# Making the gate half of every second inner token tile ahead of its turn, in an attention and mixture-of-experts block on one core

## Chip, cores, metric

One core of a Trainium2 chip runs the whole kernel. The metric is the device time in microseconds of one execution. All data is float32, apart from small one-hot tables in bf16.

## What is computed

`x` is 4096 tokens of 256. An attention part is followed by a routed feed-forward part; the change touches the second only.

```python
def _moe_linear(x, router_w, expert_w):        # 8 experts, top 2
    vals, idx = jax.lax.top_k(x @ router_w.T, K)
    probs = jax.nn.softmax(vals, axis=-1)
    combine = einsum(probs, one_hot(idx))
    for e in range(n_exp):
        out = out + combine[:, e:e + 1] * (x @ expert_w[e].T)
...
x = x + attention(_layernorm(x))
g = _moe_linear(xn, router_gate, w_gate)       # 256 -> 1024, xn = _layernorm(x)
u = _moe_linear(xn, router_up, w_up)           # 256 -> 1024
inter = jax.nn.silu(g) * u
x = x + _moe_linear(inter, router_down, w_down)  # 1024 -> 256
```

The third router looks at `inter`, so the third matrix's routing can only be made when `inter` is.

## The kernel before

**Steps.** The tokens are sorted by expert for each of the three matrices, into 71 row tiles of 128 rows. A step `g` is one row tile: its rows are fetched by an indirect DMA (`gather_rows`), transposed by TensorE (`turn`, line 1137), multiplied by the expert's slab of weights (`product`, line 1163), copied out of PSUM by ScalarE and VectorE (lines 864 and 1706) and stored in DRAM in sorted order (line 875). Steps 0 to 38 are the gate matrix for the first half of the tokens, 39 to 77 the up matrix for it, 78 to 109 gate and 110 to 141 up for the second half, and 142 to 212 the down matrix (`s` = 0 to 70). A down step reads rows of 1024 instead of 256 and scatters its result of 256 by an indirect DMA (line 678). Program order on TensorE is `turn(g + 1)`, then `product(g)`. Rows are gathered seven steps ahead for gate and up, three ahead for down (`AHEAD`).

**Inner token tiles.** There are 32 tiles `t` of 128 tokens. For each, `gather_products` (line 672) fetches four pieces of 512 KB from the sorted results: the token's two gate rows and its two up rows, into one of two sets of buffers `in4[t % 2]`, once tile `t - 2` is made (`c_done`). `inner` on ScalarE (lines 882, 883, 885) scales the first gate row, scales the first up row and takes the Silu; `inner_part` on VectorE (1713, 1716, 1723) adds the second gate row, adds the second up row and multiplies. The tile is stored, transposed by TensorE in the middle of a product (`turn_inner`, line 1174), copied (894) and multiplied by the third router (`inner_logits`, line 1181), and VectorE picks the two best experts. Two tables give the step beside which this stands:

```python
INNER_A = {85 + 11 * t // 4: t for t in range(HT)}      # tiles 0..15, steps 85..126
INNER_DOWN = {3 + t: HT + t for t in range(HT)}         # tiles 16..31, down steps 3..18
```

**Routing of the third matrix.** `DOWN_A`, the first half's, runs on VectorE in steps 127 to 138 and opens the down steps. `DOWN_B`, the rest's, runs on VectorE after down step 19, with `ranks` and four `add_to_table` on TensorE in steps 19 and 22 to 24. Down step 25 (`SURE`) is the first whose rows and expert depend on it. In the steps of `WHOLE_DOWN` VectorE is spared its copies.

**GpSimd's queue** is one program in order: gathers of rows, gathers of products, scatters. At the turn to the down matrix it waits for `DOWN_A`, gathers the gate rows of tiles 16 and 17, then the rows of down steps 0 to 2; when step 141's product is stored it gathers the up rows of tiles 16 and 17, then further rows. SyncE loads weights as expert slabs come free. `x_sb` holds the attention part's result, which is added to the output from down step 46 on; before that nothing reads it once the normalised rows are stored (step 1).

## Time and profile before

| what | us |
|---|---|
| median of 3 runs | 1367.29 |
| the three runs | 1364.98, 1367.29, 1370.79 |
| profiled execution, device time | 1364.14 |
| its span | 1362.2 |
| TensorE busy in the span | 1252.1 (92%) |
| VectorE, ScalarE, GpSimd busy | 597.0, 464.0, 449.4 |

Every view below is of that execution. A timeline row gives the start, the length, engine and line, output and inputs, and in brackets how long the engine was idle before it and what ended that. TensorE's granted clock is given as a share of its full 2.4 GHz; 0.5 would be 1.2 GHz throughout.

### The profile page before, as it was taken

The numbers are of one execution on the slowest core, as the hardware profiler recorded it, in microseconds if no ns is written. First come the engines' busy times: TensorE is split into PE (matmuls) and PEld (weight loads), VectorE is DVE, ScalarE is ACT, GpSimd is POOL, SyncE is SP. The second block draws the span as 40 slices with busy tenths as digits, with TensorE's granted clock in tenths as the row PEclk, the third lists the DMA queues.
The fourth block names the chain that finished last, engine by engine and source line by source line (L and its number), as shares of the span: only waits on it lengthen the run. The fifth ranks groups of instructions, "written<-read, shape, count | busy, mean of one in ns | idle before, by whom it ended". The sixth has DMA issues, their size and how long they took to land.

```text
span 1362.2 us, 18680 instructions
## 1 busy us (share of the span) xinstructions
PE 1252.1 (92%) x5412; PEld 813.9 (60%) x5412; DVE 597.0 (44%) x1550; ACT 464.0 (34%) x818; POOL 449.4 (33%) x451
## 2 busy tenths in 40 slices
PE   4999999997999999999998999995888897999992
PEld 2445547885544444444554555543777786888882
DVE  6355334568475462111444445361465662113323
ACT  2333431332322223222454555321555531223322
POOL 2000010112222222222644445203677624444440
PEclk9999999998999999999999999998899997999996
DMA  7222274442964469554999999756899934475545
GB/s 219 93 93 92 97 273 171 166 172 71 322 230 178 174 233 341 206 181 175 405 419 419 398 412 410 268 201 237 311 384 389 368 106 149 147 275 168 186 153 199
DMA packets 95314, 323.27 MB, mean 237 GB/s; under 512 B 13792, under 2 KB 26976, under 8 KB 86016
## 3 DMA queue, kind: packets, MB, share of 16 engines
q0 software_dynamic: 38880, 132.28, 27.5%
q1 hardware_dynamic: 25376, 93.02, 18.5%
q10 hardware_dynamic: 30976, 96.90, 18.0%
q8 instruction: 49, 0.80, 0.2%
q14 instruction: 33, 0.27, 0.1%
HBM read 196.45 MB, written 125.70 MB: 236 GB/s over the span
## 4 chain that ended last, share of the span: by engine, by line
PE 73%; DMA 9%; DVE 6%; POOL 5%; issue 4%; ACT 3%; ACTq 0%; SPq 0%; DVEq 0%; POOLq 0%
PE bank L1163 43%; PE bank L1137 6%; DMA arena<-sorted,pos_up 4%; PE bank L983 4%; PE bank L977 4%; POOL arena L672 3%; PE bank L1049 3%; PE bank L1038 2%; PE bank L1035 2%; PE bank L1005 2%; DMA sorted<-arena 2%; PE bank L1181 2%; DVE arena L1713 2%; ACT arena L882 1%; PE bank L971 1%
## 5 line engine op out<-in xcount | busy, mean ns | idle before, releaser
L1163 PE MATMUL bank<-arena 128*128 x2272 | 781.5, 490 | 1.2 <-issue 0.8
L1163 PEld LDWEIGHTS bank<-arena 128*128 128x128 f32 x2272 | 417.3, 192 | 226.5 <-issue 200.7
L661 POOL DMA_INDIRECT arena<-x_d,ids x142 | 140.7, 991 | 285.1 <-PE bank L1137 226.9
L1706 DVE COPY arena<-bank 128x512 f32<-128x512 f32 x142 | 98.1, 691 | 292.4 <-PE bank L1163 239.6
L864 ACT ACTIVATE arena<-bank 128x512 f32<-128x512 f32 x142 | 84.6, 596 | 328.6 <-PE bank L1163 300.6
L1137 PE MATMUL bank<-ident,arena 128*128 128x128 f32 x852 | 133.8, 281 | 31.6 <-issue 15.2
L1137 PEld LDWEIGHTS bank<-ident,arena 128*128 128x128 f32 x852 | 107.8, 148 | 89.8 <-issue 72.1
L843 ACT ACTIVATE arena<-bank 128x256 f32<-128x256 f32 (+1 forms) x213 | 96.7, 454 | 91.3 <-PE bank L1137 89.8
L678 POOL DMA_INDIRECT y_d<-arena,slots x71 | 75.3, 1061 | 130.9 <-ACT arena L858 123.9
L1774 DVE COPY arena<-bank 128x512 f32<-128x512 f32 x66 | 45.6, 691 | 164.5 <-PE bank L1137 163.7
L672 POOL DMA_INDIRECT arena<-sorted,pos_gate x64 | 60.5, 945 | 122.4 <-DVE arena L1723 70.3
L655 POOL DMA_INDIRECT arena<-inter_d,ids x71 | 68.7, 967 | 39.9 <-issue 21.0
L672 POOL DMA_INDIRECT arena<-sorted,pos_up x64 | 66.1, 1033 | 40.1 <-DMA sorted<-arena 20.8
L858 ACT ACTIVATE arena<-bank 128x256 f32<-128x256 f32 x71 | 27.0, 381 | 146.3 <-PE bank L1163 140.0
L1713 DVE SCALAR_TENSOR_TENSOR arena<-arena,comb_gate 128x1024 f32<-128x1024 f32 x32 | 41.2, 1287 | 67.4 <-ACT arena L882 67.4
L1181 PEld LDWEIGHTS bank<-rd_sb,arena 128*128 128x128 f32 x512 | 62.2, 192 | 8.8 <-ACT arena L894 4.2
L1174 PE MATMUL bank<-ident,arena 128*128 128x128 f32 x256 | 35.8, 284 | 27.9 <-DVE lg L1728 19.1
L983 PE MATMUL bank<-arena 128*128 128x512 f32 x128 | 58.2, 608 | 2.6 <-DVE arena L1347 2.6
L1181 PE MATMUL bank<-rd_sb,arena 128*128 128x8 f32 x512 | 59.1, 251 | 0.0
L1049 PE MATMUL bank<-arena 128*128 128x256 f32 x256 | 57.4, 382 | 1.6 <-DVE arena L1390 1.6
L631 POOL TENSOR_SCALAR arena<-arena,gamma_col,beta_col 128x512 f32<-128x512 f32 x8 | 10.2, 1280 | 144.8 <-ACT arena L771 144.8
L639 POOL TENSOR_TENSOR arena<-arena 128x1024 f32<-128x1024 f32 x8 | 18.9, 2370 | 113.6 <-ACT arena L798 113.6
(224 smaller groups left out, 1213.1 us busy)
## 6 DMA issues: line engine op xcount, KB each, us to landing
sorted<-arena ACTq DMA_DIRECT2D x142, 512.0 KB, 4.5
arena<-in_w_gate SPq DMA_DIRECT2D x16, 1024.0 KB, 7.3
arena<-in_w_up SPq DMA_DIRECT2D x16, 1024.0 KB, 8.5
inter_d<-arena ACTq DMA_DIRECT2D x32, 512.0 KB, 6.9
gate_d<-arena SPq DMA_DIRECT2D x8, 1024.0 KB, 3.9
v_d<-arena SPq DMA_DIRECT2D x8, 1024.0 KB, 3.9
arena<-gate_d SPq DMA_DIRECT2D x8, 1024.0 KB, 4.9
arena<-v_d SPq DMA_DIRECT2D x8, 1024.0 KB, 6.9
```

The costliest lines, as they stand in the source:

```text
L655: pool.indirect_dma_start(rows_down[b], None, inter_d[0:known, :], indexed(ids[r][:, s:s + 1]))\
L661: pool.indirect_dma_start(rows_in[b], None, x2_d[0:known, :], indexed(ids[r][:, s:s + 1]))\
L672: pool.indirect_dma_start(in4[t % 2][k], None, sorted_d[r][0:known, :], indexed(at)).then_inc(c_got[t % 2].sem, 16)
L678: pool.indirect_dma_start(y_d[:, :], indexed(slots[:, s:s + 1]), y_down[s % OUT_SLOTS], None)\
L843: ins = act.activation(rows_t[g % 2][:, 0:w], bank[2 * (g % 2)][:, 0:w], ACT.Copy)
L864: ins = act.activation(y[:, 0:512], bank[4 + 2 * (g % 2)][:, :], ACT.Copy)
L983: ins = pe.matmul(bank[5 + s % 2][:, :], nt_s[b][:, k, s * P:(s + 1) * P], wh_sb[:, k, 0:HID], start=(k == 0), stop=(k == KD - 1))
L1049: ins = pe.matmul(bank[4 + h][:, (s % 2) * D:(s % 2 + 1) * D], gated[c][:, s * P:(s + 1) * P], wo_sb[:, c, :], start=(c == 0), stop=(c == ...
L1137: ins = pe.transpose(bank[2 * (g % 2) + k // 4][:, (k % 4) * P:(k % 4 + 1) * P], rows[:, k * P:(k + 1) * P], ident[:, :])
L1163: ins = pe.matmul(bank[4 + 2 * (g % 2) + h][:, 0:w], rows_t[g % 2][:, k * P:(k + 1) * P], w_sb_all[:, ds(slab * SLAB + (k * width + h * w) ...
L1181: ins = pe.matmul(bank[first][:, 0:E], inter_t[:, k * P:(k + 1) * P], rd_sb[:, k, :], start=(k == 0), stop=(k == KI - 1))
L1706: dve.tensor_copy(y_s[g % Y_SLOTS][:, 512:1024], bank[5 + 2 * (g % 2)][:, :])\
```

## The change

Of the even tiles, the gate half is made apart and earlier. `gather_gate_early(n)` fetches the two gate rows of tile `t = 2n` three steps before step `EARLY_H`; ScalarE scales one of them (`early_scaled`), VectorE adds the other (`early_part`), ScalarE takes the Silu two steps later (`early_silu`). The result waits in one of eight slots `h_of`, which are the 32 KB a partition of `x_sb`. So `x_sb` is stored in DRAM (`x1_d`, 4 MB) in the first steps and read back after tile 31. For the even tiles the in-turn part fetches and scales the up rows only. The arithmetic is the same.

The tables move: tiles 0 to 15 stand at steps 85 to 122, one each 2.5 steps instead of 2.75, `DOWN_A` begins at step 123, tiles 16 to 31 stand at down steps 2 to 17, and `DOWN_B` has its `ranks` in step 18 and its table in steps 20 to 22. The weights' exponentials move from step 44 to step 30. At the turn to the down matrix the rows of down steps 0 and 1 come first, and rows go four steps ahead.

```diff
-INNER_A = {85 + 11 * t // 4: t for t in range(HT)}
+INNER_A = {85 + 5 * t // 2: t for t in range(HT)}
+HELD_H = 8
+EARLY_H = {44 + 4 * n: n for n in range(HELD_H)}
+EARLY_H.update({113 + 3 * n: HELD_H + n for n in range(HELD_H)})
+def early(t):
+    return t % 2 == 0
+def got_inner(t):
+    return sum(16 * (2 if early(k) else 4) for k in range(t % 2, t + 1, 2))
-INNER_DOWN = {3 + t: HT + t for t in range(HT)}
+INNER_DOWN = {2 + t: HT + t for t in range(HT)}
-WHOLE_DOWN = range(21, 26)
+WHOLE_DOWN = range(20, 26)
...
-        AHEAD = 3
+        AHEAD_DOWN = 4
...
+            sp.dma_start(x1_d[:, :], x_flat).then_inc(x1_stored.sem, 16)
...
+            sp.wait_ge(c_done.sem, T)
+            sp.dma_start(x_flat, x1_d[:, :]).then_inc(x1_back.sem, 16)
...
+            def gather_gate_early(n):
+                t = 2 * n
+                if n == 0:
+                    pool.wait_ge(x1_stored.sem, 16)
+                    pool.wait_ge(x2_ready.sem, x2_ready.after(M - 1))
+                if n >= 2:
+                    pool.wait_ge(h_g.sem, n - 2 + 1)
+                if n >= HELD_H:
+                    pool.wait_ge(c_done.sem, t - HT + 1)
+                known = (FIRST if t < HT else NT) * P
+                for k, into in enumerate((h_of[n % HELD_H], second_y[n // HELD_H][n % 2])):
+                    pool.indirect_dma_start(into, None, sorted_d[GATE][0:known, :],
+                                            indexed(pos["gate"][:, t, k:k + 1])).then_inc(h_got[n % 2].sem, 16)
             def gather_products(t, ks=range(4)):
-                if t >= 2 and ks[0] == 0:
+                if early(t):
+                    ks = [k for k in ks if k >= 2]
+                if t >= 2 and (ks[0] == 0 or early(t)):
                     pool.wait_ge(c_done.sem, t - 2 + 1)
...
+                if g + 3 in EARLY_H:
+                    n = EARLY_H[g + 3]
+                    if n % HELD_H == 0:
+                        products_stored(AT[GATE, (FIRST, NT)[n // HELD_H] - 1])
+                    gather_gate_early(n)
...
-            for t in range(2):
-                gather_products(HT + t, range(2))
-            for s in range(AHEAD):
+            for s in range(2):
+                gather_rows(DOWN.base + s)
+            gather_products(HT + 1, range(2))
+            for s in range(2, AHEAD_DOWN):
                 gather_rows(DOWN.base + s)
             products_stored(DOWN.base - 1)
-            for t in range(2):
-                gather_products(HT + t, range(2, 4))
-            for s in range(NT):
+            gather_products(HT)
+            gather_rows(DOWN.base + AHEAD_DOWN)
+            gather_products(HT + 1, range(2, 4))
+            for s in range(1, NT):
...
             def inner(t):
                 b = t % 2
-                act.wait_ge(c_got[b].sem, 64 * (t // 2 + 1))
+                act.wait_ge(c_got[b].sem, got_inner(t))
                 gate_0, up_0 = in4[b][0], in4[b][2]
+                if early(t):
+                    act.activation(up_0, up_0, ACT.Copy, scale=comb["up"][:, 0, t:t + 1]).then_inc(c_z0.sem, 1)
+                    return
...
+            def early_scaled(n):
+                act.wait_ge(h_got[n % 2].sem, 32 * (n // 2 + 1))
+                h = h_of[n % HELD_H]
+                act.activation(h, h, ACT.Copy, scale=comb["gate"][:, 0, 2 * n:2 * n + 1]).then_inc(h_y0.sem, 1)
+            def early_silu(n):
+                act.wait_ge(h_g.sem, n + 1)
+                h = h_of[n % HELD_H]
+                act.activation(h, h, ACT.Silu).then_inc(h_made.sem, 1)
...
-                beside(g, s, INNER_DOWN, 5)
-                if s == 19:
+                if s in (21, 22):
+                    product(g, lambda: add_to_table(DOWN_B, 2 * (s - 21), 7, 0))
+                else:
+                    beside(g, s, INNER_DOWN, 5)
+                if s == 18:
                     ranks(DOWN_B, 5, 0)
+                if s == 20:
+                    open_table(DOWN_B, 7, 0)
+                if s == 21:
+                    add_to_table(DOWN_B, 1, 7, 0)
                 if s == 22:
-                    open_table(DOWN_B, 7, 0)
-                    add_to_table(DOWN_B, 0, 7, 0)
-                if s == 23:
-                    add_to_table(DOWN_B, 1, 7, 0)
-                    add_to_table(DOWN_B, 2, 7, 0)
-                if s == 24:
                     add_to_table(DOWN_B, 3, 7, 0)
...
+                if early(t):
+                    dve.wait_ge(h_made.sem, t // 2 + 1)
...
+            def early_part(n):
+                t, h = 2 * n, h_of[n % HELD_H]
+                dve.wait_ge(h_y0.sem, n + 1)
+                dve.scalar_tensor_tensor(out=h, in0=second_y[n // HELD_H][n % 2], scalar=comb["gate"][:, 1, t:t + 1],
+                                         in1=h, op0=ALU.mult, op1=ALU.add).then_inc(h_g.sem, 1)
...
+                if g - 1 in EARLY_H:
+                    early_part(EARLY_H[g - 1])
```

Where the instructions of GpSimd stand at the turn from the up to the down matrix, behind the last row gather of step 141. `pos_gate` and `pos_up` rows are product gathers, `inter_d,ids2` rows are row gathers of down steps. Before:

```order
L672 DMA arena<-sorted0,pos_gate 128x1024 [waits c_stored0,y_stored1,c_stored1,y_stored0,c_done,y_stored2,routed]
L672 DMA arena<-sorted0,pos_gate 128x1024
L672 DMA arena<-sorted0,pos_gate 128x1024 [waits c_done]
L672 DMA arena<-sorted0,pos_gate 128x1024
L655 DMA arena<-inter_d,ids2 128x1024 x2
L655 DMA arena<-inter_d,ids2 128x1024 [waits turned_mm]
L672 DMA arena<-sorted1,pos_up 128x1024 [waits y_stored0,y_stored2,y_stored1]
L672 DMA arena<-sorted1,pos_up 128x1024 x3
L655 DMA arena<-inter_d,ids2 128x1024
L655 DMA arena<-inter_d,ids2 128x1024 [waits turned_mm]
```

and now:

```order
L681 DMA arena<-inter_d,ids2 128x1024 [waits y_stored1,c_stored0,y_stored0,c_stored1,y_stored2,routed]
L681 DMA arena<-inter_d,ids2 128x1024
L715 DMA arena<-sorted0,pos_gate 128x1024 [waits c_done]
L715 DMA arena<-sorted0,pos_gate 128x1024
L681 DMA arena<-inter_d,ids2 128x1024 [waits turned_mm]
L681 DMA arena<-inter_d,ids2 128x1024
L715 DMA arena<-sorted1,pos_up 128x1024 [waits y_stored0,c_done,y_stored2,y_stored1]
L715 DMA arena<-sorted1,pos_up 128x1024
L681 DMA arena<-inter_d,ids2 128x1024 [waits turned_mm]
L715 DMA arena<-sorted1,pos_up 128x1024 x2
```

The rows of down steps 0 and 1 moved ahead of all product gathers, the gate rows of tile 16 are gone from here, those of tile 17 stand between steps 1 and 2, and the rows of step 4 stand between the up rows of tile 16 and of tile 17.

ScalarE at the end of step 113 and in step 114, from the copy of product 113 to that of product 114; `comb_gate` rows are the scaling of gate rows, `comb_up` rows that of up rows. Before:

```order
L864 ACTIVATE arena<-bank6 128x512 [waits y_stored2,y_mm]
L875 DMA sorted1<-arena 128x1024 [waits out_half,y_ready]
L843 ACTIVATE arena<-bank2 128x256 [waits y_mm,turned_mm]
L882 ACTIVATE arena<-arena,comb_gate 128x1024 [waits c_got1]
L883 ACTIVATE arena<-arena,comb_up 128x1024
L885 ACTIVATE arena<-arena 128x1024 [waits c_g]
L864 ACTIVATE arena<-bank4 128x512 [waits y_stored0,y_mm]
```

and now:

```order
L914 ACTIVATE arena<-bank6 128x512 [waits y_stored2,y_mm]
L925 DMA sorted1<-arena 128x1024 [waits out_half,y_ready]
L943 ACTIVATE x_sb<-x_sb,comb_gate 128x1024 [waits h_got0]
L893 ACTIVATE arena<-bank2 128x256 [waits y_mm,turned_mm]
L933 ACTIVATE arena<-arena,comb_up 128x1024 [waits c_got0]
L914 ACTIVATE arena<-bank4 128x512 [waits y_stored0,y_mm]
```

A scaling of an early tile (`x_sb`, tile 16) with its wait for `h_got0` now stands at the end of step 113, ahead of the copy that TensorE needs for step 115 (`bank2`), and its Silu comes at step 115; the in-turn tile behind it scales the up rows only.

## Rows read from the trace of the kernel before

**Rows 1.** Windows; busy us of each engine, PEclk, DMA share, GB/s:
```profile
500.00:661.00 161.00, 161.00 (x448) 74.68 (x445) 33.92 (x58) 43.31 (x94) 48.16 (x51) 1.00 0.68 243
661.00:803.00 142.00, 134.09 (x537) 75.02 (x535) 66.31 (x121) 70.86 (x111) 67.92 (x70) 0.99 1.02 413
923.50:966.90 43.40, 24.71 (x106) 19.13 (x106) 8.27 (x10) 8.25 (x13) 14.05 (x14) 0.76 0.67 240
966.90:1094.50 127.60, 108.38 (x722) 97.45 (x720) 75.61 (x145) 76.28 (x105) 91.76 (x86) 0.99 0.97 370
```

**Rows 2.** Timeline of PE, 919 to 964: start us, us, instruction, [idle before]:
```profile
919.93 3.60 PE L1163 MATMUL bank<-arena 128*128 x8
931.59 1.94 PE L1137 MATMUL bank<-ident,arena 128*128 128x128 f32 x8 [8.06 <-issue]
933.32 5.66 PE L1163 MATMUL bank<-arena 128*128 x8
...
940.61 3.72 PE L1163 MATMUL bank<-arena 128*128 x16 [0.76 <-issue]
...
958.52 1.97 PE L1137 MATMUL bank<-ident,arena 128*128 128x128 f32 x8 [9.87 <-DMA arena<-inter_d,ids]
960.29 4.15 PE L1163 MATMUL bank<-arena 128*128 x16
```

**Rows 3.** Timeline of POOL, first gather of the second matrix's rows after the turn:
```profile
947.75 0.94 POOL L672 DMA_INDIRECT arena<-sorted,pos_up  x1 [20.84 <-DMA sorted<-arena]
```

**Rows 4.** Timeline of PE, one inner token tile in the third matrix's steps:
```profile
982.80 1.06 PE L1174 MATMUL bank<-ident,arena 128*128 128x128 f32 x8 [1.60 <-DVE lg L1728]
```

**Rows 5.** Waits between 966 and 1096: us, times, longest:
```profile
PE bank L1174 <- DVE lg L1728: 19.1, 13, 3.2
```

**Rows 6.** Timeline of POOL, 983 to 990, the same tile's four gathers:
```profile
983.74 0.96 POOL L672 DMA_INDIRECT arena<-sorted,pos_gate  x1 [0.30 <-issue]
...
987.49 1.52 POOL L672 DMA_INDIRECT arena<-sorted,pos_up  x1 [0.30 <-issue]
```

**Rows 7.** Timeline of DVE, 981 to 1000:
```profile
981.35 1.23 DVE L1723 TENSOR_TENSOR arena<-arena 128x1024 f32<-128x1024 f32 x1
...
997.10 1.28 DVE L1716 SCALAR_TENSOR_TENSOR arena<-arena,comb_up 128x1024 f32<-128x1024 f32 x1
998.42 1.23 DVE L1723 TENSOR_TENSOR arena<-arena 128x1024 f32<-128x1024 f32 x1
```

**Rows 8.** Timeline of ACT, 994 to 998:
```profile
994.72 1.15 ACT L882 ACTIVATE arena<-arena,comb_gate 128x1024 f32<-128x1024 f32 x1 [1.65 <-DMA arena<-sorted,pos_up]
```

**Rows 9.** Line 672 between 966 and 1096, from issue to landing:
```profile
DMA to landing us min/median/max: 5.4/6.7/8.3
```

**Rows 10.** DMA issues 650 to 860: KB each, median us to landing:
```profile
sorted<-arena ACTq DMA_DIRECT2D x44, 512.0 KB, 8.1
...
arena<-sorted,pos_up POOLq DMA_INDIRECT x30, 13.7
```

**Rows 11.** Timeline of PE, 1125 to 1145:
```profile
1125.87 0.50 PE L1089 MATMUL bank<-arena 128*128 128x92 bf16 x8
1133.53 1.94 PE L1137 MATMUL bank<-ident,arena 128*128 128x128 f32 x8 [7.16 <-issue]
1136.67 1.97 PE L1137 MATMUL bank<-ident,arena 128*128 128x128 f32 x8 [1.21 <-DMA arena<-inter_d,ids]
1138.43 5.51 PE L1163 MATMUL bank<-arena 128*128 x16
```

**Rows 12.** Timeline of DVE, 1103 to 1117:
```profile
1103.83 0.42 DVE L1511 COPY ranks_in<-bank 128x256 f32<-128x256 f32 x1 [2.12 <-PE bank L1076]
...
1113.24 0.54 DVE L1631 TENSOR_TENSOR arena<-arena,slot_start 128x368 bf16<-128x368 bf16 x1
...
1115.76 0.54 DVE L1631 TENSOR_TENSOR arena<-arena,slot_start 128x368 bf16<-128x368 bf16 x1
```

**Rows 13.** Timeline of POOL at 1128:
```profile
1128.59 1.54 POOL L655 DMA_INDIRECT arena<-inter_d,ids  x1 [18.54 <-DVE slots L1657]
```

54 lines of the change are left out of this document (36 added, 18 removed).

## The prediction

> **What bounds the kernel now.** I read the windows first. TensorE is busy 92% of the span, so a gain can only come from its idle stretches and from stretches at a lower clock; the rest is work that the change doesn't touch. The windows [rows 1] show where these lie: between 661 and 803 (the first inner tiles) TensorE lacks 7.9 us with the DMA share at 1.02; between 923.5 and 966.9 (the turn to the down matrix) it lacks 18.7 us and its clock falls to 0.76; between 966.9 and 1094.5 (the inner tiles of the down steps) it lacks 19.2 us with a DMA share of 0.97. The PE timeline adds the wait for the second routing at 1125 to 1137 [rows 11]. From 500 to 661 TensorE is never idle and the DMA share is 0.68 [rows 1].
>
> Then I read what ends each. At the turn, two waits for rows: 8.06 us before step 142's turn and 9.87 us before step 145's, each followed by slow instructions [rows 2]. In the down steps it is 19.1 us of `turn_inner` waiting for VectorE [rows 5]. The row names a small VectorE copy, but what comes late is the product of line 1723, which ends at 981.35 + 1.23 = 982.58 in the example; TensorE starts at 982.80 [rows 4, 7]. That is a loop over two tiles of one buffer set: tile made at 982.58, first gather 983.74, fourth gather 987.49 [rows 6], ScalarE starts at 994.72 when the gather has landed [rows 8], tile made at 998.42 + 1.23 = 999.65 [rows 7]. The loop takes 17.07 us for two tiles, 8.5 us each, and 127.6 us for 15 tiles [rows 1] is 8.51 each. TensorE alone needs 108.4 / 15 = 7.2 each [rows 1]. So the down steps with inner tiles are bound by the gather and its chain.
>
> **The turn to the down matrix, first wait.** `DOWN_A` is closed four steps earlier before step 142's turn, and rows of down steps 0 and 1 are the first gathers behind it. Four steps are 4 x 3.7 us, more than the 8.06 us that was lacking. It removes 8.06, the 0.76 behind it, and the slow instructions: the transposes took 1.94 instead of 1.04 to 1.07 and the product 5.66 instead of 3.60 [rows 2], together 8.06 + 0.76 + 0.9 + 2.06 = **11.8 us**. The clock was at its lower level (1.2 GHz) there, after the idle stretch; without the idle stretch it stays at 2.4.
>
> **Second wait.** The rows of steps 2 and 3 no longer wait for the store of product 141, so the 9.87 us go. What is late next is tile 16, which now stands at down step 2. Its up rows need that store. Product 141 ended at 933.32 + 5.66 = 938.98, and the gather behind its store began at 947.75 [rows 2, 3]: 8.8 us. From the end of product 141: second up gather issued at 8.8 + 1.25 = 10.0; landed at least 5.4 later [rows 9], 15.4; then one scaling of 1.15 [rows 8], one addition of 1.28 and the product of 1.23 [rows 7], 3.6 in all, made at 19.0. TensorE gets to the middle of step 144 after two and a half products and three turns, 2.5 x 3.6 + 3 x 0.85 = 11.5. So a new wait of 7.5 us takes the old one's place, and I add 1.0 for slow instructions behind it (the old one had 0.9 + 0.5 [rows 2]). Old: 9.87 + 0.93 + 0.53 = 11.3. Gain **2.8 us**. Bounds: if the gathers land after 8.3 [rows 9] the gain is -0.1; if the store lands 3 us sooner since nothing is slow before it, 5.8.
>
> **Inner tiles of the down steps.** Per pair of tiles one gate pair of gathers is gone: 1.05 of some 6.6 MB (eight product gathers, two row gathers and two stores of 0.52 MB, and two scatters), 16%. The even tile needs one scaling, not two and a Silu. The odd tile keeps four gathers and the same chain, in the same buffers: made, 1.2 to the first gather, 3.75 to the fourth, landing, 4.93 of chain (994.72 to 999.65). Only the landing can shrink. It was 987.49 to 994.72 = 7.2 in the example with a full DMA; I take 5.5, by the smallest of the stage, 5.4 [rows 9], as the share falls under 1. Loop 1.2 + 3.75 + 5.5 + 4.93 = 15.4, say 15.5. Tiles 17 to 31 are seven such pairs, 7 x (17.0 - 15.5) = **10.6 us**. Bounds: 0 if the landing stays, and 7 x (17.0 - 14.3) = 19 if TensorE's own 7.15 a tile becomes the limit.
>
> The Trainium skill, "DMA: Bandwidth & Descriptors", section "Anatomy of one DMA", says that one transfer from GpSimd's queue takes about 2.0 us and its bytes at 436 GB/s. For 512 KB this is an estimate of 3.2 us, under every landing of this stage [rows 9], which had other transfers beside them; by it the loop would be 13.1 us and TensorE the limit, the second rival below.
>
> **Second routing.** The four `add_to_table` stand at down steps 21 and 22 and `ranks` one step earlier, so the table closes about 19 us after `ranks`, where it closed 1126.4 - 1103.8 = 22.6 us after it [rows 11, 12]. VectorE allows it: its second one-hot is done at 1116.30, 12.5 us after `ranks` and 2.5 us after the first [rows 12], and two more are done at 17.5 to 18. The gather goes out 2.2 us behind the table (1126.4 to 1128.59 [rows 11, 13]) and its rows were used 4.9 us later, at 1133.53. That makes 19 + 7.1 = 26.1 us after `ranks`, while TensorE has six steps of 4.35 and the table's 1.5, 27.6 us, to do. The wait is hidden with 1.5 us to spare. It removes 7.16 + 1.21 idle and 0.9 + 0.9 + 1.9 of slow instructions (1.94, 1.97 and 5.51 against 1.04, 1.04 and 3.62) [rows 11]: **12.1 us**. If the cover fails by a whole product it is 8. The read-back of `x_sb` starts at tile 31, into an almost idle stretch, and is done before that gather.
>
> **First half's inner tiles.** Eight tiles fetch 1.05 MB less, but 16 tiles now take 37 steps, not 41, and the early gathers of tiles 16 to 24 fall into steps 110 to 122 on top. GpSimd, the bound queue here, now waits at step 110 for the store of product 109 (8.1 us median landing), then issues two early gathers and the two of tile 12, which land 13.7 us later when the queues are full [rows 10]. ScalarE wants the first at step 113, three steps of 3.7 us and one inner tile of 2.7 (7.2 less a product and a turn) after product 110, at 14 us. Queued behind ScalarE's wait are the copy for step 115, tile 12's scaling and the copy of product 114: TensorE stands. With half-full queues I make it 8 + 1 + 9 - 14 = 4 us, and with full ones 9 to 11. Against it stand the 7.9 us that the early part loses now [rows 1], with a load that falls by a tenth. I take **+2 us**, between +7 and -10.
>
> **What is only added.** In steps 44 to 74 ScalarE gets 2.2 us and VectorE 1.3 us each fourth step of 14.6 us, where they are busy 43.3 and 33.9 of 161 us; the gathers and the 4 MB store meet a DMA share of 0.68 [rows 1]. In steps 114 to 135 the early additions of 1.3 us meet `DOWN_A`'s work on VectorE, whose one-hots alone take 2.5 us a step [rows 12] beside its copy, in a step of 3.7. I charge **-1 us** in all, between 0 and -5. If that cover were gone each early tile would cost its full step of lateness (last rival).
>
> **Sum.** 11.8 + 2.8 + 10.6 + 12.1 + 2 - 1 = 38.3 us. From the profiled execution's own 1364.1 this is 1325.8. That execution was 3.2 us faster than the median of the three runs, so from the median it is 1329.0. I give 1328.
>
> **Rivals.** (1) *The landing doesn't shrink.* Gathers come from one queue at 1.25 us each and 0.52 MB, which alone is 420 GB/s, so fewer of them may leave each as slow. Against it: the share was 0.97 over the whole stage. The loop stays 17.0, the middle gains nothing: 38.3 - 10.6 - 2 = 25.7, time 1341. (2) *TensorE becomes the limit in the down steps.* 8.6 us more: 1319. For it speaks that the landings spread from 5.4 to 8.3 [rows 9], so that they hang on the load; against it, that none was under 5.4. The Trainium skill's rule above is on its side. (3) *The denser middle stalls.* Steps 85 to 122 lose 10 us more instead of gaining 2: 1340. For it speaks a share of 1.02 there already [rows 1]. (4) *The second routing is as late as before*, because VectorE's one-hots miss their place in step 22: 1340. (5) *Slower than before.* ScalarE takes its queue in order, and each of the 16 early scalings waits for a landing. If GpSimd's lead of three steps, 11 us, is less than issue and a full queue's landing, 1.25 + 13.7 = 15.0 [rows 10], each costs TensorE up to 3.7 us: 59 us, time 1328 + 59 = 1387. It decides from 38.3 / 16 = 2.4 us each. Against it: GpSimd runs about two more steps ahead outside the inner tiles, and the first eight gathers meet a share of 0.68.
>
> **How the numbers follow.** Forecast 0.61; (1) 0.16; (2) 0.09; (3) 0.07; (4) 0.03; (5) 0.04. The forecast's own bounds are 1320 to 1337. To leave out no more than 2 in 10 the range takes in (1), (2) and (3), and some of their sums: 1314 to 1347. A measurement of this kernel can tell some 0.5%, 7 us, from no change. All cases but (5) are faster by more than that; mixtures of (1), (3) and (4) reach 1355, and I give 0.03 to no change: faster 0.93, slower 0.04.
>
> **What would show it.** No wait before the turn of step 142 and the clock at full level there; one wait of some 7 us in the middle of down step 2 (`turn_inner`), ended by VectorE's last multiplication of tile 16, and none before step 145's turn. Then two tiles per 15.5 us, with long waits at odd tiles only and a landing of 5.5 us. No idle stretch before down step 25. In steps 113 to 115 a wait of ScalarE for a gather of `sorted` into `x_sb`, and TensorE behind it. It would be wrong if the odd loop stays at 17 us, or if waits of ScalarE for such gathers appear at other early steps.

## The result and the profile after

The changed kernel takes **1351.5 us** (median of 11 runs, 1346.3 to 1358.6), against 1365.3 of the kernel before in 11 runs beside them: ratio 0.990, 95% interval 0.987 to 0.993. It is 1% faster, a small step but clear of the scatter of the runs: 13.8 us between the medians and 17.9 us between the two profiled executions (1364.14 and 1346.25, the latter the fastest of its eleven runs; span 1362.2 and 1344.5). The forecast was 1328, its range 1314 to 1347: the sign was right, and less than half of the 38.3 us came.

Line numbers of after: `product` 1230, `turn` 1204, `turn_inner` 1241, ScalarE's copy of a turned tile 893, product gathers 715, row gathers of down steps 681, `inner` 935, 936 and 938 (933 for even tiles), `inner_part` 1782, 1785 and 1795, early tiles 702, 943 and 948.

The spans of the two profiles can be laid side by side between fixed places of the work. Tile 15 stands four plain steps earlier and tiles 16 to 31 one down step earlier than before; these shifts are taken out here (3.655 us for a plain step and 4.33 us for a down step).

| stretch | predicted gain, us | measured gain, us |
|---|---|---|
| start to the first product (untouched) | 0 | 1.7 |
| first product to tile 0 (what is only added) | -1 | -5.9 |
| tiles 0 to 15 | 2 | 1.3 |
| tile 15 to tile 16 (the turn: 11.8 + 2.8) | 14.6 | 14.2 |
| tile 16 to tile 31 (inner tiles of the down steps) | 10.6 | -4.6 |
| tile 31 to the last product (second routing) | 12.1 | 10.8 |
| last product to the end | 0 | 0.2 |
| sum | 38.3 | 17.7 |

Two rows hold nearly the whole shortfall of 20.6 us: 15.2 in the down steps, 4.9 ahead of tile 0.

Windows of after (columns as in [rows 1]), of the same four stretches, the third and fourth shifted with the program:

```profile
500.00:661.00 161.00, 157.38 (x424) 72.45 (x424) 40.03 (x55) 55.03 (x103) 60.87 (x65) 0.99 0.78 282
661.00:803.00 142.00, 141.52 (x588) 81.37 (x587) 66.81 (x130) 65.31 (x108) 58.76 (x63) 1.00 1.00 394
909.00:944.00 35.00, 33.70 (x127) 20.65 (x128) 8.19 (x13) 8.82 (x19) 8.39 (x9) 1.00 0.75 258
944.00:1075.50 131.50, 107.40 (x672) 97.25 (x671) 66.37 (x136) 58.65 (x87) 82.89 (x77) 0.91 0.88 314
```

TensorE lacks 3.6 us where it lacked nothing, next to nothing from 661 to 803, 1.3 us at the turn instead of 18.7, and 24.1 us in the down steps with inner tiles, where it lacked 19.2 (6.8 of the 24.1 are tile 16's wait), although the DMA share fell from 0.97 to 0.88.

**The turn.** Timeline of PE of after:

```profile
928.56 3.60 PE L1230 MATMUL bank<-arena 128*128 x8
...
933.80 3.72 PE L1230 MATMUL bank<-arena 128*128 x16 [0.76 <-issue]
...
951.26 1.97 PE L1241 MATMUL bank<-ident,arena 128*128 128x128 f32 x8 [6.82 <-DVE arena L1795]
953.02 3.43 PE L1230 MATMUL bank<-arena 128*128 x8
...
958.91 1.89 PE L1230 MATMUL bank<-arena 128*128 x8
```

and timeline of POOL, the first row gather and the first up gather there:

```profile
909.69 0.94 POOL L681 DMA_INDIRECT arena<-inter_d,ids  x1 [12.55 <-DVE slots L1725]
...
940.79 0.94 POOL L715 DMA_INDIRECT arena<-sorted,pos_up  x1 [13.91 <-DMA sorted<-arena]
```

Both waits for rows of [rows 2] are gone, and the one of tile 16 stands in their place: 6.82 us, ended by VectorE's multiplication of the tile. Behind it `turn_inner` took 1.97 us instead of 1.04, and the half product after it 3.43 us instead of 1.89, with a granted clock of 0.52 from 951.2 to 956.4: 2.5 us of slowness. The working said 7.5 + 1.0. The 0.76 us before product 142, which the working counted as removed, is still there (933.80). From the end of product 141, 928.56 + 3.60 = 932.16, the up gather goes out after 8.6 us (8.8 in the working, from [rows 2, 3]) and TensorE takes up the tile after 19.1 (19.0).

**The second routing.** Timeline of PE, down steps 25 and 26:

```profile
1119.61 1.04 PE L1204 MATMUL bank<-ident,arena 128*128 128x128 f32 x8
1121.77 1.09 PE L1204 MATMUL bank<-ident,arena 128*128 128x128 f32 x8 [1.12 <-DMA arena<-inter_d,ids]
```

The 7.16 us of [rows 11] are gone; the 1.21 us behind them stay as 1.12.

**Inner tiles of the down steps.** Waits between 944 and 1075 (us, times, longest), to be read against [rows 5]:

```profile
PE bank L1241 <- DVE lg L1806: 17.2, 5, 5.6
ACT arena L935 <- DMA arena<-sorted,pos_up: 16.2, 5, 5.4
```

The waits are fewer and longer. Timeline of PE of three tiles:

```profile
977.50 1.06 PE L1241 MATMUL bank<-ident,arena 128*128 128x128 f32 x8 [2.82 <-DVE lg L1806]
...
984.48 1.04 PE L1241 MATMUL bank<-ident,arena 128*128 128x128 f32 x8
...
995.40 1.94 PE L1241 MATMUL bank<-ident,arena 128*128 128x128 f32 x8 [3.82 <-DVE lg L1806]
```

Only odd tiles wait, as forecast. But these two come 17.9 us apart, and the loop takes 17.5 us on average (122.8 us for tiles 17 to 31; 120.4 before), not 15.5. The loop in its parts, POOL, ACT and DVE ([rows 6 to 8] of before):

```profile
978.46 0.96 POOL L715 DMA_INDIRECT arena<-sorted,pos_gate  x1 [0.31 <-issue]
...
980.97 1.88 POOL L715 DMA_INDIRECT arena<-sorted,pos_up  x1 [0.30 <-issue]
983.16 0.95 POOL L715 DMA_INDIRECT arena<-sorted,pos_up  x1 [0.30 <-issue]
```

```profile
990.26 1.15 ACT L935 ACTIVATE arena<-arena,comb_gate 128x1024 f32<-128x1024 f32 x1 [3.63 <-DMA arena<-sorted,pos_up]
```

```profile
976.06 1.22 DVE L1795 TENSOR_TENSOR arena<-arena 128x1024 f32<-128x1024 f32 x1
...
993.96 1.22 DVE L1795 TENSOR_TENSOR arena<-arena 128x1024 f32<-128x1024 f32 x1
```

Tile made at 977.28; first gather 1.2 later, fourth 4.7 after that (3.75 predicted; one issue took 1.88 us instead of 0.94), ScalarE starts 7.1 after the fourth (5.5 predicted, 7.2 before), chain 4.9. Sum 17.9. Line 715 as a whole:

```profile
DMA to landing us min/median/max: 4.5/5.3/8.9
```

The median did fall, from 6.7 [rows 9] to 5.3. The transfer that the loop waits for, the fourth of a burst, did not. Over the seven odd tiles from 19 to 31 the first gather landed 4.8 us after its issue in the mean (6.2 before), the fourth 7.3 us (7.3 before; 6.3 to 8.9 now, 6.5 to 8.3 before), and the fourth was issued 4.2 us after the first (3.75 before). With 1.2 to the first gather and 4.9 of chain that is 17.6 us a loop.

Windows of one loop show what the lower DMA share is made of (columns as before; the DMA share is the last but one):

```profile
959.00:976.50 17.50, 15.68 (x105) 14.21 (x103) 8.41 (x20) 8.50 (x13) 10.55 (x11) 1.00 0.94 339
976.50:978.50 2.00, 0.99 (x9) 1.03 (x10) 1.53 (x8) 0.18 (x1) 1.69 (x2) 1.00 0.35 133
978.50:994.00 15.50, 13.08 (x89) 11.87 (x87) 7.11 (x13) 7.50 (x12) 9.46 (x9) 0.99 0.93 343
994.00:996.30 2.30, 0.90 (x5) 0.93 (x6) 1.87 (x7) 0.58 (x2) 1.68 (x1) 0.50 0.19 77
```

The DMA engines are nearly as full as before while the odd tile's rows come in (0.93 and 0.94, against 0.97 over the stage before), and fall idle when its last arithmetic is done and nothing more may be fetched. The lower share is a hole between bursts, not a thinner stream.

**What is only added.** Around step 46, timeline of PE, then of ACT:

```profile
528.95 5.37 PE L1230 MATMUL bank<-arena 128*128 x8 [2.99 <-ACT arena L893]
```

```profile
525.27 0.60 ACT L914 ACTIVATE arena<-bank 128x512 f32<-128x512 f32 x1 [5.79 <-DMA sorted<-arena]
...
525.89 1.28 ACT L948 ACT_TABLE_LOAD   x1
...
527.18 1.06 ACT L948 ACTIVATE x_sb<-x_sb 128x1024 f32<-128x1024 f32 x1
528.14 0.36 ACT L893 ACTIVATE arena<-bank 128x256 f32<-128x256 f32 x1
```

ScalarE waited 5.79 us for the landing of a product's store, then loaded a table and took the early Silu ahead of the copy that TensorE needed; the product behind it took 5.37 us instead of 3.60. DMA issues 500 to 560 of after (KB each, median us to landing):

```profile
sorted<-arena ACTq DMA_DIRECT2D x16, 512.0 KB, 7.4
...
arena<-x_d,ids POOLq DMA_INDIRECT x16, 8.3
```

Before, the two were 5.2 and 5.5 us. The early gathers fell on the seven loads of weights by SyncE in that stretch, which the share of 0.68 over 161 us had hidden. The 3.0 us have two parts that this trace doesn't separate: the store that landed late, and the 2.3 us of table load and Silu ahead of the copy.

**The collision at step 110.** Timelines of POOL, ACT and PE:

```profile
796.19 0.94 POOL L702 DMA_INDIRECT x_sb<-sorted,pos_gate  x1 [13.81 <-issue]
```

```profile
813.04 1.15 ACT L933 ACTIVATE arena<-arena,comb_up 128x1024 f32<-128x1024 f32 x1 [5.39 <-DMA arena<-sorted,pos_up]
```

```profile
816.82 1.97 PE L1241 MATMUL bank<-ident,arena 128*128 128x128 f32 x8 [5.53 <-DVE arena L1795]
```

The collision is there, with 5.5 us for the forecast 4, but ScalarE waits for the rows of tile 12, behind the early ones in the queue, and not for the early ones.

### The profile page after: what moved, and what is told of

The parts are those of the page before. It is cut to its first block, busy times and chain, and to the rows that moved or that the text cites. A ratio compares the mean times of both kernels' runs of the same rounds, so it can differ in the third digit from the quotient of the medians.

```text
span 1344.5 us, 18701 instructions
## 1 busy us (share of the span) xinstructions
PE 1250.9 (93%) x5412; PEld 817.1 (61%) x5412; DVE 595.7 (44%) x1549; ACT 462.5 (34%) x819; POOL 447.9 (33%) x451
## 4 chain that ended last, share of the span: by engine, by line
PE 76%; DMA 10%; DVE 6%; POOL 3%; ACT 2%; issue 2%; ACTq 0%; DVEq 0%; POOLq 0%; SPq 0%
PE bank L1230 45%; DMA arena<-sorted,pos_up 6%; PE bank L1204 6%; PE bank L1050 4%; PE bank L1044 4%; PE bank L1116 3%; DMA sorted<-arena 3%; PE bank L1248 2%; PE bank L1105 2%; PE bank L1102 2%; PE bank L1072 2%; POOL arena L715 2%; PE bank L1241 2%; PE bank L1038 1%; PE bank L1025 1%
## 5 line engine op out<-in xcount | busy, mean ns | idle before, releaser
L687 POOL DMA_INDIRECT arena<-x_d,ids x142 | 137.7, 970 | 238.4 <-PE bank L1204 177.5
L1204 PEld LDWEIGHTS bank<-ident,arena 128*128 128x128 f32 x852 | 105.1, 145 | 63.6 <-issue 56.5
L1241 PE MATMUL bank<-ident,arena 128*128 128x128 f32 x256 | 37.8, 296 | 32.0 <-DVE lg L1806 17.2
L1241 PEld LDWEIGHTS bank<-ident,arena 128*128 128x128 f32 x256 | 31.5, 152 | 47.0 <-DVE arena L1795 43.0
L1785 DVE SCALAR_TENSOR_TENSOR arena<-arena,comb_up 128x1024 f32<-128x1024 f32 x32 | 41.0, 1281 | 41.1 <-ACT arena L933 41.1
L1050 PE MATMUL bank<-arena 128*128 128x512 f32 x128 | 56.5, 593 | 1.8 <-DVE arena L1415 1.8
L1044 PE MATMUL bank<-arena 128*128 128x512 f32 x128 | 57.1, 599 | 0.0
```

The source lines that it names most:

```text
L687: pool.indirect_dma_start(rows_in[b], None, x2_d[0:known, :], indexed(ids[r][:, s:s + 1]))\
L1044: ins = pe.matmul(bank[3 + c % 2][:, :], wh_sb[:, k, HID + c * P:HID + (c + 1) * P], nt_s[b][:, k, :], start=(k == 0), stop=(k == KD - 1))
L1050: ins = pe.matmul(bank[5 + s % 2][:, :], nt_s[b][:, k, s * P:(s + 1) * P], wh_sb[:, k, 0:HID], start=(k == 0), stop=(k == KD - 1))
L1204: ins = pe.transpose(bank[2 * (g % 2) + k // 4][:, (k % 4) * P:(k % 4 + 1) * P], rows[:, k * P:(k + 1) * P], ident[:, :])
L1241: ins = pe.transpose(bank[first + 2 * (k // 4)][:, (k % 4) * P:(k % 4 + 1) * P], inter[t % 2][:, k * P:(k + 1) * P], ident[:, :])
```

## The experiments

All ratios are to the kernel before, run beside each. The last three columns are from the one profiled execution of each kernel; a loop is two inner tiles, tiles 17 to 31 divided by seven.

| kernel | median us | ratio, 95% | first product to tile 0 | tiles 0 to 15 | loop in down steps |
|---|---|---|---|---|---|
| before | 1365.3 | | 327.1 | 201.5 (4 steps more) | 17.2 |
| after | 1351.5 | 0.987 to 0.993 | 333.1 | 185.6 | 17.5 |
| e1 no tile made apart | 1341.1 | 0.981 to 0.987 | 327.6 | 191.7 | 16.7 |
| e2 first half only | 1339.2 | 0.979 to 0.985 | 334.7 | 176.9 | 18.0 |
| e3 second half only | 1365.9 | 0.999 to 1.004 | 329.0 | 203.6 | 17.5 |
| e4 first series later | 1347.3 | 0.986 to 0.993 | 329.2 | 186.6 | 17.6 |
| e5 in-turn gathers first | 1347.6 | 0.984 to 0.990 | 338.4 | 184.9 | 17.6 |
| e9 two sets | 1330.1 | 0.972 to 0.978 | 333.0 | 186.8 | 14.6 |
| e10 two sets, e4, e5 | 1321.8 | 0.967 to 0.971 | 326.7 | 183.8 | 14.4 |
| e11 second series later | 1344.1 | 0.982 to 0.987 | 335.9 | 177.9 | 17.7 |
| e12 two sets, both later | 1320.0 | 0.965 to 0.970 | 334.8 | 176.9 | 15.0 |
| e13 e12, store of `x` paced | 1318.6 | 0.964 to 0.968 | 326.2 | 178.1 | 15.0 |
| e7 no even up rows, one run | 1358.4 | | 334.8 | 186.5 | 18.4 |
| e8 two of four odd gathers, one run | 1329.3 | | 337.8 | 185.8 | 14.2 |

One execution scatters, and the table shows by how much, since several kernels have the same instructions in a stretch. Up to tile 0 that holds for after, e2, e5, e7, e8, e9 and e11: 333.0 to 338.4 us. For tiles 0 to 15 it holds for after, e7, e8 and e9: 185.6 to 186.8 us. For the loop it holds for after, e4, e5 and e11: 17.5 to 17.7 us.

### Which part of the change does what: e1, e2, e3

e1 keeps all moves (tables, gathers at the turn, routing), and makes no tile apart, with no store of `x`; e2 and e3 make apart the first or the second half's even tiles alone.

```diff
 def early(t):
-    return t % 2 == 0
+    return False                      # e1; its EARLY_H is empty
+    return t % 2 == 0 and t < HT      # e2
+    return t % 2 == 0 and t >= HT     # e3
```

> All moves of the change kept (inner tiles each 2.5 steps, down tiles from step 2, first rows ahead at the turn, four ahead, second routing earlier), but no half is made apart: every tile gathers four pieces, x stays where it was. Theory A (the moves carry the gain and the halves made apart give back what they bring): the turn and the second routing keep their 14 and 11 us, the steps 44 to 84 are as before (5.9 us less than in the changed kernel), the inner tiles in steps 85 to 122 lose some 10 to 20 us more since they need 447 GB/s; in the down steps 16 tiles take 8.5 us each as before (127.6 us from the first to the last). Time 1345 to 1360. Rival B (the halves made apart are what makes the denser places possible): steps 85 to 122 stall by over 25 us, time 1370 or more.

> Only the even tiles of the first half are made apart (steps 44 to 74), those of the second half are not. If the stall of 5.5 + 1.1 us in steps 113 to 118 comes from the early gathers of the second half and the wait ahead of them, it is gone: tile 12's transposes come without a wait. If it comes from the weights of the third matrix, it stays. Down tiles: 15 intervals of 8.5 us = 127.6 if the halves bring nothing there (theory A), and over 132.2 if they bring something. Time by A: about the changed kernel's 1351.5 less 7 for the stall, less 4.6: 1340. By the rival 1352 or more.

> Only the even tiles of the second half are made apart (steps 113 to 134). Steps 44 to 84 then carry no early gathers, only the store of x: from product 0 to tile 0's transposes 327 us as before, where the changed kernel takes 333, if the early halves cost those 5.9 us; 333 if the store of x does. Steps 85 to 122 get all four pieces for each tile at the denser spacing: by the sum of bytes (447 GB/s against 412) they lose 10 to 15 us more than in the changed kernel.

The moves alone give 1341.1, 23 us under before and 10 us under the whole change. So the part that names the change costs 10 us net, and the moves pay for all of the gain. By medians that cost lies in the second half's early tiles: they make it 12.3 us slower where the first half is made apart too (after against e2) and 24.8 us slower where it isn't (e3 against e1). The first half's early tiles gain 14.4 us beside the second half's (after against e3) and 1.9 us without them (e2 against e1), which the scatter of four runs each can't tell from nothing.

e2 gains 14.8 us in tiles 0 to 15 against e1 and loses 7.2 ahead of tile 0 and 9.2 in tiles 17 to 31, which it doesn't touch: that loop differs between e1 (16.7) and e2 (18.0) with the same gathers; the cause stays open.

e3 is as slow as before: its tiles 0 to 15 take 203.6 us with an unthinned stream and eight early tiles on top, with one wait of 8.7 us at tile 12 in its trace; its down loop, 17.5, lies between those of e1 and e2, which gather all four pieces of every tile there. Making the second half apart thus brought nothing in the down steps that the scatter lets one see, and cost steps 110 to 122.

Two of the expectations missed: e1 came out below the 1345 to 1360 of theory A, since its tiles 0 to 15 took 6.1 us more than after's and not 10 to 20 more, and e3 took 18.0 us more there instead of 10 to 15.

### The two stalls one by one: e4, e5

```diff
-EARLY_H = {44 + 4 * n: n for n in range(HELD_H)}
+EARLY_H = {56 + 3 * n: n for n in range(HELD_H)}      # e4
```

e5 leaves the table alone and puts the block `if g + 3 in EARLY_H` behind `gather_products(INNER_A[g] + 2)`, so that in a step with both the in-turn tile is fetched first.

> The changed kernel, with the first eight halves at steps 56, 59 .. 77 instead of 44, 48 .. 72: behind the eight loads of weights that fill the queues from 491 to 547 us. If the wait of 3.0 us before product 52 and its slow product come from stores that land late beside these loads (ScalarE waited 5.8 us for one), they are gone: from product 0 to tile 0's transposes 328 us instead of 333, time 5 us under the changed kernel, 1346. If they come from ScalarE's work alone (table load, Silu ahead of the copy for the next step), a wait of 2 to 3 us stands at step 58 instead.

> The changed kernel, with GpSimd's early gathers of a step behind its in-turn gathers of that step, not ahead of them. At step 110 tile 12's up rows no longer stand behind the wait for product 109's store (13.8 us of idle GpSimd) and two early gathers. If that wait is what made tile 12 late, its 5.5 us wait of TensorE and the slow instructions behind it go; ScalarE may then wait for the early rows of tile 16 at step 113 instead (1 to 3 us). Time 4 to 7 us under the changed kernel. If the full queues alone make tile 12 late, the wait stays at 4 to 6 us.

e4: 3.8 us less ahead of tile 0, no wait of 2 to 3 us at step 58. Alone this would be within the scatter of that stretch, but the traces agree: between 500 and 562 us TensorE waits 2.3 to 5.9 us in the seven kernels with the early tiles at step 44, 1.2, 0.4, 0 and 0 us in the four with them at step 56 (e4, e10, e12, e13), and not at all in before, e1 and e3, which have none there. So the early tiles beside the loads of weights are the cause. ScalarE still waits up to 4.9 us for stores in e4's trace at that place, so a late store alone isn't enough. The median is 4.2 us under after's, but the intervals of the two ratios overlap, so that this gain in time is not shown.

e5: the wait of 5.5 us becomes four of 1.5 to 2.4 us, tiles 0 to 15 take 184.9 instead of 185.6. The order in GpSimd's queue decides which tile is late and not how much is lost. That the sum is set by what the DMA engines have to move in those steps is argued here; e11 below bears it out. Its median is 3.9 us under after's, with ratios whose intervals overlap, and its stretches don't show a gain (its profiled execution was the slowest of its four runs).

### What holds the loop of the down steps: e7, e8, e9

e7 leaves out the up gathers of the even tiles from 18 on, e8 two of the four gathers of the odd tiles from 19 on (so their outputs use stale rows). e9 computes everything: odd tiles' gate rows alternate between two sets of buffers, the second being those that the even tiles no longer use, and are fetched one loop earlier.

```diff
+                if t >= HT + 2 and early(t):        # e7
+                    return
...
+                if t >= HT + 2 and not early(t):    # e8
+                    ks = (1, 3)
```

```diff
+        gate_rows = lambda t: in4[(t // 2 + 1) % 2][0:2] if t % 2 and t >= HT else in4[t % 2][0:2]
...
+            def gather_odd_gate(t):
+                if t - 4 >= HT:
+                    pool.wait_ge(c_done.sem, t - 4 + 1)
...
+                if s in INNER_DOWN and s > min(INNER_DOWN) and early(INNER_DOWN[s]) and INNER_DOWN[s] + 3 < T:
+                    gather_odd_gate(INNER_DOWN[s] + 3)
```

> The changed kernel without the up gathers of the even tiles 18 to 30 (their content is left out): 1.05 of 5.5 MB per pair and two of ten issues of GpSimd gone, none of them in the odd tile's own four. If the fourth odd gather lands late because what is issued behind and beside it shares the engines, its landing falls from 7.1 to about 5 us and the loop from 17.5 to 15.5 us: 7 pairs, 14 us less from tile 16 to 31 (118 instead of 132). If only the odd tile's own four gathers and its chain count, the loop stays at 17 to 17.5 us (129 to 132).

> The changed kernel with two of four gathers left out for the odd tiles 19 to 31 (content left out): the same bytes gone as in the run beside it, but from the loop. Two issues of 1.25 us less, and a shorter burst: loop 17.5 - 2.5 - 2 = 13, under TensorE's own 14.3 for two tiles, so 7 pairs at 14.3: 107 us from tile 16 to 31 instead of 132. If bandwidth alone were the limit both runs would give the same time.

> The changed kernel, complete, where the odd down tiles have a second set of buffers for their gate rows: the two that the early halves used for their second rows and no longer need. The gate rows of an odd tile are fetched one step after the tile four before it is made, only its two up rows wait for the tile two before. Same bytes. If the loop over one buffer set is the limit, it is now 1.2 + 1.25 + 6 + 4.9 = 13.4, under TensorE's 14.3: 7 pairs at 14.3 to 15, tile 16 to 31 in 108 to 113 us instead of 132, time some 20 us less, 1331. If the bytes are the limit (5.5 MB a pair at 385 GB/s is 14.3 us, and the queues had a share of 0.8 to 0.95), 15.5 to 17 us a pair and 8 to 14 us less.

e7 moves another 1.05 MB less in each loop, as much again as the change had taken away there, and the loop is not shorter: 128.9 / 7 = 18.4 us, in a profile whose DMA share from 970 to 1080 is 0.70. Tiles 16 to 31 take 137.2 us, above both forecasts, and the fourth odd gather lands later than in after, 8.0 us in the mean instead of 7.3. Why it does stays open. One of its loops, timelines of POOL and of ACT:

```profile
1001.47 1.89 POOL L717 DMA_INDIRECT arena<-sorted,pos_up  x1 [0.30 <-issue]
1003.66 0.96 POOL L717 DMA_INDIRECT arena<-sorted,pos_up  x1 [0.30 <-PE bank L1206]
```

```profile
1012.52 1.15 ACT L937 ACTIVATE arena<-arena,comb_gate 128x1024 f32<-128x1024 f32 x1 [5.38 <-DMA arena<-sorted,pos_up]
```

The fourth gather of the odd tile was used 8.9 us after its issue although nothing of the even tile was in flight. The windows of that loop, DMA share last but one:

```profile
1006.00:1008.00 2.00, 2.00 (x14) 1.79 (x12) 0.00 (x0) 1.09 (x2) 1.53 (x2) 1.00 0.99 399
...
1010.00:1012.00 2.00, 2.00 (x12) 1.53 (x10) 0.00 (x0) 0.00 (x0) 0.00 (x0) 1.00 0.98 371
1012.00:1014.00 2.00, 0.09 (x1) 0.00 (x0) 0.30 (x1) 1.48 (x2) 0.00 (x0) 1.00 0.19 76
1014.00:1016.00 2.00, 0.00 (x0) 0.00 (x0) 2.00 (x2) 1.69 (x3) 0.00 (x0) 1.00 0.06 23
```

Four gathers, two row gathers and two stores, some 4.2 MB, are issued within 10 us of each other; the burst keeps the engines full until 1012, and then they stand nearly idle while VectorE and ScalarE finish the odd tile. Halving the odd tile's burst (e8) puts the loop at 99.1 / 7 = 14.2, TensorE's own time, with no wait over 0.9 us at a tile after 16. That is compatible with a limit by bytes of the odd tile as well as by its one buffer set. e9 decides: same bytes as after, 102.3 / 7 = 14.6. Its windows and the landing of the early fetched gate rows:

```profile
954.00:1065.50 111.50, 107.82 (x725) 98.48 (x726) 68.19 (x142) 61.44 (x91) 81.20 (x73) 0.98 0.97 369
```

```profile
DMA to landing us min/median/max: 6.1/6.9/8.3
```

The landings are as long as before (median 6.9 against the 6.7 of [rows 9]) and nobody waits for them: TensorE lacks 3.7 us in 111.5. The bytes are those of after. What held the loop was that all four gathers of an odd tile had to wait for the one set of buffers; without that the DMA engines carry 369 GB/s there instead of 314. The kernel without any tile made apart but with a second set of buffers, for instance in the 32 KB of `x_sb`, was not run, so how much of e9's gain needs the early tiles is open.

### Putting the early tiles elsewhere: e11, e10, e12

e11 changes one number of after; e12 is e9 with both series later; e10 is e9 with e4 and e5.

```diff
-EARLY_H.update({113 + 3 * n: HELD_H + n for n in range(HELD_H)})
+EARLY_H.update({118 + 3 * n: HELD_H + n for n in range(HELD_H)})
```

> One number changed against the kernel after: the second half's early tiles stand at step 118 + 3n instead of 113 + 3n, so that GpSimd no longer stands before product 109's store and five of eight meet the steps 123 to 139, which have no inner tiles. Theory (what is only added was mis-sized because the early gathers, 16 of 512 KB, collide with the inner tiles of steps 110 to 122): tiles 0 to 15 then take 180 us or less instead of 185.6 (176.9 with no early tiles there), no wait at tile 12, and the median is 4 to 8 us under the changed kernel's. Rival (ScalarE's and VectorE's work on the early tiles in a busy stretch is what costs, wherever it stands): the stall moves to steps 118 to 139, where VectorE has the third matrix's routing of the first half as well, the time from tile 15 to tile 16 grows by what tiles 0 to 15 gain, and the median stays within 3 us. The down steps stay as they are by both, 123 us for tiles 17 to 31.

> The kernel with two buffer sets for the odd tiles' gate rows, the first half's early tiles at step 56 + 3n, and in steps 85 to 122 the in-turn gathers issued ahead of the early ones where both fall on one step. In the kernel after, that order alone changed little (tiles 0 to 15 184.9 instead of 185.6: one wait of 5.5 us became four of 1.5 to 2.3). Expected: tiles 17 to 31 at 100 to 103, 4 us less before tile 0, 185 for tiles 0 to 15, median 1326; against the kernel with both series later it tells whether the order of the queue or the place of the early tiles matters. If the place matters, this one is 4 us or more slower than that.

> The kernel with two buffer sets for the odd tiles' gate rows in the down steps (1330.1), with both early series later: the first half's at step 56 + 3n, past the loads of the next slabs of weights (it gained 3.8 us in the profile when made alone), the second half's at 118 + 3n. If the costs are separate ones, the three parts add: tiles 17 to 31 at 100 to 103 us, steps 44 to 57 back to no stall, tiles 0 to 15 at 180 or less, median 1316 to 1322. If what is taken out in one place only comes back in another (the DMA engines are full from 661 us on), the time stays at 1326 to 1330.

e11: tiles 0 to 15 in 177.9 instead of 185.6, no wait at tile 12, 98.1 against 97.3 from tile 15 to tile 16, median 7.4 us less, all as the first theory had it. The windows of steps 110 to 122, after and then e11:

```profile
790.00:860.00 70.00, 62.69 (x263) 36.71 (x262) 33.49 (x65) 35.74 (x54) 36.71 (x37) 0.98 0.97 378
```

```profile
790.00:860.00 70.00, 69.83 (x291) 39.88 (x290) 35.72 (x71) 34.84 (x56) 33.06 (x34) 1.00 0.98 382
```

The DMA engines move as much per microsecond in both (378 and 382 GB/s); e11 moves the rest in steps 123 to 139, where they have room (a share of 0.84 in after from 854 to 951 us, 0.89 in e11 from 860 to 948). e10, with the second series at its old place and the other order, is at 1321.8 and e12 at 1320.0: 4 us or more between them were expected if the place matters, and the intervals overlap, so with two sets of buffers the place isn't shown to matter. Tiles 17 to 31 took 104.8 us in e12, over its forecast of 100 to 103, and 100.9 in e10.

In e12 the 7 us gained before tile 15 come back partly: GpSimd waits 14 us for the last early addition at step 140 before it fetches the rows of down steps 2 and 3, and TensorE stands 7.37 us there, with 2.41 for tile 16 behind (6.7 in all in e10). The first gather behind that wait, in e12's timeline of POOL:

```profile
924.05 0.94 POOL L714 DMA_INDIRECT arena<-sorted,pos_gate  x1 [13.99 <-DVE x_sb L1821]
```

Part of the rest is the next point.

### The store of x: e13

```diff
-            sp.dma_start(x1_d[:, :], x_flat).then_inc(x1_stored.sem, 16)
+            for i in range(8):
+                sp.wait_ge(y_mm.sem, AT[GATE, 14 + 2 * i])
+                part = slice(i * T * D // 8, (i + 1) * T * D // 8)
+                sp.dma_start(x1_d[:, part], x_flat[:, part]).then_inc(x1_stored.sem, 16)
```

> The kernel with two buffer sets and both early series later (1320.0), where the 4 MB store of x is issued in eight pieces of 512 KB, one each second step from product 14 on, instead of at once. In that kernel's profile the store at once took 15.9 us to land, the product stores beside it 9.1 us at the median (2.6 before), and TensorE then stood 4.93 us at 409.6, waiting for a copy of ScalarE that was queued behind a wait for such a store. Theory (a single large transfer delays what shares the DMA engines with it, and that was the part of 'what is only added' that I had costed at nothing): product stores land in 3 to 4 us there, the wait at 409.6 is gone, first product to tile 0 is 329 to 331 instead of 334.8, median 1315 to 1317. Rival (the bytes cost, however they are spread, or the wait varies from run to run without regard to the store): no change in the first-product-to-tile-0 time beyond 1 us, median 1319 to 1321.

DMA issues 380 to 412, of e12, then of e13 (KB each, median us to landing):

```profile
x_d<-x_sb SPq DMA_DIRECT2D x1, 4096.0 KB, 15.9
sorted<-arena ACTq DMA_DIRECT2D x7, 512.0 KB, 9.1
```

```profile
sorted<-arena ACTq DMA_DIRECT2D x8, 512.0 KB, 3.9
x_d<-x_sb SPq DMA_DIRECT2D x3, 512.0 KB, 3.5
```

Timeline of PE of e12:

```profile
409.60 6.26 PE L1251 MATMUL bank<-arena 128*128 x7 [4.93 <-ACT arena L912]
```

The wait of 4.93 us at 409.6 in e12's trace (ScalarE had waited 11.15 us for a store ahead of it) is gone, and the first product to tile 0 takes 326.2 instead of 334.8, more than forecast. The median moved by 1.4 us only, where 3 to 5 were forecast, and the two kernels' runs overlap (1314.3 to 1319.1, 1316.4 to 1324.9). The wait comes with the one store: between 385 and 425 us TensorE waits in ten of the eleven profiles with the store at once, and never in before, e1 (no store) and e13 (paced). Its size varies: 1.0 us in after, 1.3 to 4.3 in e2 to e5, e7 to e9 and e11, 4.9 in e12, none in e10, 2.5 in the mean of the eleven. That pacing the store makes the kernel faster is not shown by the times.

e13 has the lowest median, 1318.6 us, ratio 0.966 (0.964 to 0.968); e12 can't be told from it, and e10's interval (0.967 to 0.971) touches its own.

## Why the prediction was wrong, point by point

- **First and second wait at the turn** (11.8 + 2.8): right, 14.2 together. The new wait at tile 16 was there, 6.8 us for 7.5; the slow instructions behind it cost 2.5 us and not 1.0, which the table books in the row of the down steps. The 0.76 us counted as removed stayed.
- **Second routing** (12.1): right, 10.8; the small wait of step 26 stayed.
- **Inner tiles of the down steps** (10.6): the step that failed, -4.6 measured. The words were "Only the landing can shrink", and "I take 5.5, by the smallest of the stage". The landing that counts took 7.3 us in the mean of seven loops, as before, and not 5.5; the four issues took 4.2 us and not 3.75 (7.1 and 4.7 in the loop shown). Taking the smallest landing was wrong in kind: the smallest are first gathers of a burst, the loop waits for the last (4.8, 4.9, 5.6 and 7.1 in order, in the loop shown). e7 shows that even twice the relief leaves it, and e9 that the loop shortens when the gate rows no longer wait for the one set of buffers. Of the -4.6, 2.2 lie between tiles 16 and 17, which is the slowness right behind the new wait; the loop itself went from 17.2 to 17.5, within what it varies between e1 and e2. Two slips of the working are small beside this: the loop before was 17.2 and not 17.0 in the mean, and 7 x 1.5 is 10.5.
- **Rival (1), the landing doesn't shrink**, gave the mechanism ("fewer of them may leave each as slow") and had 0.16. Its 1341 kept the rest of the sum; the time was 10 us above it, most of it by the -4.6 of the down steps, where this rival had no change, and by what is only added. What I held against it, a share of 0.97 over the stage, was no argument: a mean share says nothing about the share inside the burst.
- **Rival (2), TensorE the limit**, is what the kernel does as soon as the buffers let it (e9, 14.6 a loop). It came not by shorter landings: the shortest in after was 4.5 us, and the early fetched gate rows of e9 took 6.1 us or more. By the rule of the Trainium skill, "DMA: Bandwidth & Descriptors", section "Anatomy of one DMA", one gather would take 3.2 us, an estimate. The traces differ from it by 1.3 us and more, all beside other transfers, and they decide here; no run shows a gather alone.
- **What is only added** (-1, bound -5): mis-sized, -5.9, and -5.9 to -11.3 over the seven profiles with the same instructions there, so that after's is one of the mildest. Two places, both a transfer meeting others where the mean share was low: the loads of weights around step 46 (2.3 to 5.9 us of waits) and the 4 MB store (0 to 4.9 us). The term needed the DMA share at those microseconds, not over 161 us.
- **First half's inner tiles** (+2): 1.3 in the sum, near the forecast partly by luck, as a difference of larger things: 4.8 lost by the denser places (e1 against before), 14.8 gained by the thinner stream (e2 against e1), 8.7 lost again by the early gathers of the second half (after against e2; 7.7 against e11), the collision at step 110 being the largest part of that at 5.5.
- **Rival (5), ScalarE's early scalings block**: not seen at any of the 16 scalings in after's trace. What cost time were late stores and late rows of other tiles beside the early gathers, and once the early Silu ahead of a copy.
- With e9's buffers the time is the forecast one, 1330.1. That is a coincidence of sizes: tiles 17 to 31 take 18.1 us less than before, near the bound of 19 for TensorE as the limit and not the forecast 10.6, and what is only added takes part of it back.

## What to carry to other kernels

Where a loop runs over one set of buffers, taking work from its neighbour may shorten nothing, as here: look for a second set before fewer bytes (here the buffers freed by the change itself). Price a landing by the last transfer of its burst and by the DMA share in windows as short as the burst, never by the smallest landing or the stage's mean. When a change bundles moves with an idea, run the moves alone: here they gave 1341 of themselves, and the idea cost 10 us; with the second set the two together are 11 us under the moves alone (1330).

## What was not expected of the hardware

- Four gathers of 512 KB from one queue, issued within 4.7 us, landed 4.8, 4.9, 5.6 and 7.1 us after issue. In the mean of seven such bursts the fourth took 7.3 us before and after, and 8.0 us in e7, where less was in flight beside it.
- Beside one store of 4 MB, which lands in 14 to 16 us, product stores of 512 KB landed in 3.8, 5.1 and 9.1 us at the median in after, e10 and e12 (2.6 before): the same instructions there, with very different times.
- An issue of a gather by GpSimd takes 0.94 us, but single ones take 1.88 or 1.89, in the same place of the loop in after and e7.
- Behind waits of 3.8, 5.6 and 6.8 us TensorE's eight transposes of a tile took 1.94 to 1.97 us instead of 1.04, with a granted clock of 0.50 (1.2 GHz); behind one of 2.8 us they took 1.06, behind one of 4.4 us 1.33, all in after. The length of the wait alone doesn't decide it: waits of 2.4 us in e1 and of 2.8 us in e2 gave 1.84 and 1.94 us.
